# Transposing each pixel of x1 once into a DRAM scratch, and loading every band's sources from it

## The chip, the cores and the metric

The program runs on all 8 cores of one Trainium2 chip. Each core computes two of the 16 images, with no exchange between cores. The metric is the device time of the slowest core, in microseconds (us). The engines named here are TensorE (PE in the profile, its weight loads PEld), VectorE (DVE), ScalarE (ACT), GpSimd (POOL) and SyncE (SP), which issues every transfer of this kernel.

## The reference, cut to what matters

An image is 128 channels of 56 x 56 pixels, in float32. Two blocks follow each other; the change is in the second.

```
x = x + L0(_gn(x))        # a mixing block; its result is called x1 below, once normalised by _gn
x = x + L1(_gn(x))        # a deformable 3 x 3 convolution, group norm, relu

offset = conv3x3(x1, offset_w) + offset_b               # 18 channels: dy, dx of each of 9 taps
py = base_y + dy ; px = base_x + dx                     # where tap k of pixel (h, w) samples
samp = bilinear(x1 at (py, px)), zero outside the image # 4 corners, per tap
out[o, h, w] = sum over k, c of samp[k, h, w, c] * weight[o, c, k]
```

## The kernel before

**Deformable convolution as matrix multiplications.** The image is cut into 10 x 10 tiles of output pixels (`TILES` = 10, 5 x 5 pixels, 8 at the edges). What a tile can sample lies in a window of 11 x 11 source pixels (`WIN` = 11, `SRC` = 121). A row of ten tiles is a band; there are 20 bands (`BANDS`), ten for each image, taken in the order `ORDER`. For a band `g` and a tap, PE spreads the offsets over the 121 source positions (`hats`, L1631), ACT takes distances and a hat function (L998, L1002), DVE multiplies (L1335) and cuts at zero (L1345; ACT does it, L1008, in the first four bands). That gives `S`, the bilinear weights, 121 rows by pixels. PE then multiplies a tile's sources `gT` (121 source pixels by 128 channels) by `S` (`samples`, L1592), ACT copies the result to `sampled` (L976), and PE multiplies it by the nine taps' weights (`convolution`, L1603).

**Sources of a band.** Each of the ten windows of a band is brought into `gT` in three steps: POOL copies the 11 x 11 window out of the padded image into `win` (`windows`, L845), PE transposes it (`transposes`, L1614, a matrix multiplication by the identity), DVE copies the transposed pixels from PSUM to `gT` (`sources`, L1355). Four windows go together, so a band has three groups, of 4, 4 and 2. Windows overlap, so a pixel is transposed about four times over the bands of an image. `gT` has one buffer: a group of band g is copied to it when the samples of band g - 1 have read the tiles.

**Order of the work.** One list, `ORDER_OF_WORK`, gives the order on all compute engines; every engine walks it and runs its part, in order. The deformable part is a loop of steps `(g, t)`, g from 0 to 20, t from 0 to 9. Step g makes the weights `S` of band g, samples band g - 1, and convolves band g - 2. What runs beside it is put at fixed places: in steps 0 to 3 the last taps of the first block of image 1 (`tap`), in steps 4 to 7 the rest of its first block, in steps 7 to 9 its offset convolution (`off`, L1576), later the end of image 0. Before step 0 stands the offset convolution of image 0, 18 pieces (`off`, 0), mixed with taps of image 1.

**PSUM banks.** Eight banks: 0 to 3 for hats, 4 and 5 (and 7 in some steps) a ring for samples and convolutions, 6 and 7 for the source transposes, the small matmuls and the taps of image 1.

**SP's queue.** SP issues in the order of its own program and waits in it: loads, the staged copies of the first block (L754), then per image the constant coordinates (`load_coords`, L759) and the offsets (`move_offsets`, L767, 12 transfers and then 9), and the stores of the output (L774). Hats of the first band of an image wait for the offsets of the rows it needs; the third band needs all.

Of the kernel before, what the change touches and what calls it, by code (L numbers as in the profile page):

```python
# [25 lines left out]
C = 128  # L26
CORES = 8
IMAGES = 2
# [41 lines left out]
WIN_GROUPS = -(-TILES // WIN_TILES)  # L70
SLOW_GROUPS = SLOW_CHUNKS // WIN_TILES

# [28 lines left out]
def band_of(g):  # L101

    return ORDER[g % TILES]
# [7 lines left out]
WIN_AT = (4, 7, TAPS)  # L111


def window_read_at(g):

    return WIN_AT if g < CHUNKS - EARLY else (5, 8, TAPS)


WINDOWS_AT = (0, 3, 6)


# [80 lines left out]
def work_order():  # L202
# [129 lines left out]
def bank_uses():  # L332
# [13 lines left out]
    def side(s):  # L346
        i, beside_deform[0] = beside_deform[0], beside_deform[0] + 1
        return 6 + i % 2 if s < CHUNKS - EARLY else 6

    def ring(use):  # L350


        free = CHUNKS - EARLY <= step < CHUNKS - EARLY + 3 or step > CHUNKS - EARLY + 6
        banks = (4, 5, 7) if free and use[0] == "sample" else (4, 5)
# [4 lines left out]
    for stage, *at in ORDER_OF_WORK:  # L359
# [10 lines left out]
        elif stage == "tap":  # L370
# [4 lines left out]
            else:  # L375
                take(("tap", n, u), u % 4 if step is None else side(step))
        elif stage == "off" and at[2] == 0:
            take(("off", *at[:2]), 4 + at[1] if at[0] == 0 else 7)
        elif stage == "step":
# [13 lines left out]
            if step < BANDS and t in WIN_AT:  # L393
                take(("sources", step * WIN_GROUPS + WIN_AT.index(t)), side(step))
# [16 lines left out]
def build(nc, dram):  # L411
    x_d, out_d = dram["x"], dram["out"]
    ctx = ExitStack()
    with ctx:
# [10 lines left out]
        gsel = sb("gsel_sb", [C, C])  # L425
        ones = sb("ones_sb", [C, C])
        ke_w = sb("ke_w_sb", [STAGED, QUARTERS, COLS, QUARTER])
        c1_w = sb("c1_w_sb", [C, C])
        em1_w = sb("em1_w_sb", [C, 2, C])
        em2_w = sb("em2_w_sb", [C, TAPS * KGROUPS])  # L430
        em2_hi = sb("em2_hi", [C, TAPS * KGROUPS], F32R)
        em2_lo = sb("em2_lo", [C, TAPS * KGROUPS], F32R)
# [61 lines left out]
        gT = sb("gT", [SRC, TILES, C])  # L494
        win = sb("win", [C, 2, WIN_TILES * SRC])


        x_of = x_0, x_1
# [26 lines left out]
        slow_S = gT[0:SLOW_SRC].rearrange("p j c -> p (j c)")[:, 0:2 * CPX].rearrange("p (a q) -> p a q", a=2)  # L525
# [82 lines left out]
        win_copied = sem("win_copied")  # L608
        win_mm = sem("win_mm")
        win_read = sem("win_read")  # L610
# [58 lines left out]

        def group(k):  # L670
            return range(WIN_TILES * k, min(WIN_TILES * (k + 1), TILES))
# [60 lines left out]
        def _(sp):  # L732
# [28 lines left out]
            def move_offsets(n, parts, R):  # L761

                for i, cs in enumerate(OFF_ROUNDS):
                    sp.wait_ge(off_ready.sem, off_ready.value(n, i + 1))
                    for j, c in enumerate(cs):
                        for a in range(3):
                            sp.dma_start(R[a * REP:a * REP + OFFCH, c * CPX:(c + 1) * CPX], parts[j * REP:j * REP + OFFCH, a, i, :]  # L767
                                         ).then_inc(off_moved[c].sem, 16)
# [27 lines left out]
            with sp.If(sp.value_load(flag_i[0:1, 0:1], min_val=0, max_val=C) > 0):  # L796
                sp.dma_start(sel[:, :, 0:SLOW_SRC], dram["slow_sel"]).then_inc(slow_in.sem, 16)
                for m in range(IMAGES):
                    move_offsets(IMAGES + m, parts_of[0], R_of[0])
# [5 lines left out]
        def _(pool):  # L805
# [28 lines left out]
            def windows(g, k):  # L834

                w = WIN_GROUPS * g + k
                d, s = divmod(g, TILES)
                if s == 0 and k == 0:
                    pool.wait_ge(xp1_ready.sem, xp1_ready.value(d + 1, 0))
                if w >= 2:  # L840
                    pool.wait_ge(win_mm.sem, w - 1)
                y, x = 1 + TSTEP * ORDER[s], 1 + TSTEP * WIN_TILES * k
                take_wait(w)
                for j in range(len(group(k))):
                    last = pool.tensor_copy(  # L845
                        win[:, w % 2, j * SRC:(j + 1) * SRC].rearrange("p (r w) -> p r w", w=WIN),
                        xp1_of[d][:, y:y + WIN, x + TSTEP * j:x + TSTEP * j + WIN])
                last.then_inc(win_copied.sem, 1)

# [15 lines left out]
            for stage_name, *at in ORDER_OF_WORK:  # L865
# [16 lines left out]
                elif stage_name == "step":  # L882
                    g, t = at
                    if g < BANDS and t in WINDOWS_AT:
                        windows(g, WINDOWS_AT.index(t))

# [20 lines left out]
        def _(act):  # L907
# [55 lines left out]
            def offsets_first(n, i, place, parts):  # L963
# [3 lines left out]
                                     bias=vec("offset_b", rows)).then_inc(off_hi.sem, 1)  # L967

# [64 lines left out]
            for stage_name, *at in ORDER_OF_WORK:  # L1033
# [16 lines left out]
                elif stage_name == "off_split":  # L1050
                    offsets_first(*at, bank[BANKS[("off", *at)][0][0]], parts_of[at[0]])
                elif stage_name == "step":
# [36 lines left out]
        def _(dve):  # L1089
# [257 lines left out]
            def sources(g, k):  # L1347
                w = WIN_GROUPS * g + k
                tiles = group(k)
                place = bank[BANKS["sources", w][0][0]]  # L1350
# [464 lines left out]
```

## Time and profile before

| | us |
|---|---|
| median of 3 runs (561.64 to 562.95) | 562.09 |
| the profiled execution, its own time | 562.64 |
| its span on the slowest core, from the first to the last instruction | 560.9 |
| spans of the other cores | 558.1 to 559.7 |
| PE busy in that span | 488.7 (87%) |
| DVE busy | 362.8 (65%) |
| ACT busy | 347.0 (62%) |
| POOL busy | 191.5 (34%) |

The profile is of one execution, on the slowest core. Its own time is 0.55 us above the median and 1.7 us above its span (562.64 - 560.9, what lies around the instructions). The deformable steps fill 213.7 to about 526 us of the span: steps are cut below where PE starts the first hats of a step. Busy times of PE are of pipelined matmuls: one starts before the last has ended, so what a matmul costs is read from start to start.

### The profile page before, as it was taken

The page shows a single profiled execution, that of the slowest core. Times are in us where ns is not written, and L with a number is a line of the kernel's source. Part 1 is how long each engine was busy: PE and PEld are TensorE (multiplying, and loading weights), DVE is VectorE, ACT ScalarE, POOL GpSimd, SP SyncE. Part 2 cuts the span into 40 slices and gives each one's busy share as a digit, 9 for nine tenths or more (in the row PEclk, how much of TensorE's full clock was granted, in tenths as well). Part 3 has the DMA queues.
Part 4 walks back from the last instruction along what each step waited for, and adds up shares of the span by engine and source line. Part 5 has one row for each costly group of instructions (what it writes and reads, how often), then busy time and mean ns, then how long its engine had stood idle before and what let it go on. Part 6 is the DMA issues. An engine that isn't in the chain of part 4 may idle for free.

```text
span 560.9 us, 7920 instructions; the slowest of 8 cores (558.1 to 560.9 us)
## 1 busy us (share of the span) xinstructions
PE 488.7 (87%) x2512; PEld 313.0 (56%) x2512; DVE 362.8 (65%) x815; ACT 347.0 (62%) x805; POOL 191.5 (34%) x404
## 2 busy tenths in 40 slices
PE   0598999999576997899999999999998999999980
PEld 0343334555375344567666674555676767877660
DVE  3402377999877789977656986534566666666414
ACT  1265523343131015999888986756898999999623
POOL 1000004686763177656333633212221443222000
PEclk9999999999976997999999999999999999999995
DMA  8566634050000000000000000000000002000003
GB/s 238 151 148 160 153 80 114 23 117 29 5 1 2 2 13 12 1 3 0 1 0 2 0 2 3 2 14 6 6 1 1 1 1 116 2 0 2 0 1 119
DMA packets 10406, 21.46 MB, mean 38 GB/s; under 512 B 3189, under 2 KB 5257, under 8 KB 10232
## 3 DMA queue, kind: packets, MB, share of 16 engines
q1 hardware_dynamic: 10360, 20.89, 14.3%
q8 instruction: 23, 0.38, 0.3%
q14 instruction: 23, 0.19, 0.1%
HBM read 5.27 MB, written 3.21 MB: 15 GB/s over the span
## 4 chain that ended last, share of the span: by engine, by line
PE 53%; ACT 15%; DVE 13%; issue 8%; SPq 5%; DMA 2%; POOL 2%; ACTq 0%; POOLq 0%; DVEq 0%
PE pair L1592 10%; PE pair L1603 9%; PE pair L1631 6%; PE pair L1576 6%; ACT pair L998 6%; SPq L754 5%; PE pair L1559 4%; PE pair L1523 4%; PE pair L1560 3%; ACT S L1002 3%; ACT sampled L976 3%; PE pair L1614 3%; DVE x L1275 2%; DVE S L1335 2%; DMA x<-in_x 2%
## 5 line engine op out<-in xcount | busy, mean ns | idle before, releaser
L998 ACT ACTIVATE pair<-pair 121x560 f32<-121x560 f32 (+1 forms) x180 | 125.1, 695 | 31.3 <-PE pair L1631 30.6
L1335 DVE SCALAR_TENSOR_TENSOR S<-pair,S 121x280 f32<-121x280 f32 (+1 forms) x180 | 86.5, 481 | 72.4 <-ACT S L1002 70.8
L1592 PE MATMUL pair<-S,gT 121*128 121x225 f32 (+3 forms) x416 | 131.5, 400 | 1.4 <-DVE S L1345 0.5
L1603 PE MATMUL pair<-sampled,def_w 128*128 128x280 f32 (+2 forms) x378 | 123.3, 414 | 0.9 <-ACT sampled L976 0.9
L976 ACT ACTIVATE sampled<-pair 128x225 f32<-128x225 f32 (+2 forms) x208 | 84.8, 409 | 14.6 <-PE pair L1592 13.5
L1226 DVE SCALAR_TENSOR_TENSOR xp<-pair,gw,vp 128x448 f32<-128x448 f32 x119 | 77.7, 676 | 12.0 <-PE pair L1560 10.8
L1002 ACT ACTIVATE S<-pair 121x280 f32<-121x280 f32 (+1 forms) x180 | 79.8, 443 | 0.1
L1603 PEld LDWEIGHTS pair<-sampled,def_w 128*128 128x128 f32 x378 | 69.3, 189 | 15.5 <-ACT sampled L976 2.1
L1592 PEld LDWEIGHTS pair<-S,gT 121*128 121x128 f32 x416 | 67.7, 190 | 16.1 <-ACT sampled L976 6.1
L832 POOL TENSOR_TENSOR y_im<-y_im,xp 128x448 f32<-128x448 f32 x42 | 45.3, 1079 | 47.3 <-DVE xp L1232 41.6
L832 POOL TENSOR_TENSOR xp<-xp 128x448 f32<-128x448 f32 x42 | 46.0, 1096 | 31.3 <-DVE xp L1232 27.3
L1345 DVE TENSOR_SCALAR S<-S 121x280 f32<-121x280 f32 (+1 forms) x144 | 54.1, 376 | 0.0
L845 POOL COPY win<-xp 128x121 f32<-128x121 f32 x200 | 51.7, 299 | 0.0
L1631 PE MATMUL pair<-R,sel 101*121 101x280 bf16 (+1 forms) x180 | 42.0, 316 | 8.3 <-DVE S L1335 7.7
L816 POOL TENSOR_TENSOR rstd<-var,half_neg 128x1 f32<-128x1 f32 x8 | 4.4, 549 | 122.1 <-DVE var L1126 122.1
L1355 DVE COPY gT<-pair 121x512 f32<-121x512 f32 (+1 forms) x60 | 35.7, 595 | 15.5 <-PE pair L1614 12.8
L821 POOL TENSOR_TENSOR idle<-half_neg 128x1 f32<-128x1 f32 x60 | 12.7, 211 | 91.1 <-PE pair L1614 90.9
L1631 PE MATMUL pair<-y_im,sel 101*121 101x280 bf16 (+1 forms) x180 | 39.7, 302 | 2.7 <-DVE S L1335 1.9
L1631 PEld LDWEIGHTS pair<-R,sel 101*121 101x121 bf16 x180 | 20.1, 136 | 35.4 <-DVE S L1335 25.1
L1523 PE MATMUL pair<-stage,ke_w_sb 96*32 96x448 f32 x336 | 36.8, 545 | 2.4 <-DMA stage<-xp 2.4
L1614 PEld LDWEIGHTS pair<-ident,win 128*121 128x121 f32 x200 | 30.6, 186 | 12.4 <-DVE gT L1355 4.2
L1576 PE MATMUL pair<-xp,off_w 128*32 128x448 f32 x252 | 34.4, 551 | 0.6 <-DVE xp L1298 0.6
(155 smaller groups left out, 672.0 us busy)
## 6 DMA issues: line engine op xcount, KB each, us to landing
stage<-xp SPq DMA_DIRECT2D x48, 130.2 KB, 2.4
stage<-xp SPq DMA_DIRECT2D x72, 72.2 KB, 2.1
x<-in_x SPq DMA_DIRECT2D x2, 896.0 KB, 6.7
out<-d_im SPq DMA_DIRECT2D x1, 1568.0 KB, 5.4
x<-in_x SPq DMA_DIRECT2D x2, 672.0 KB, 8.3
out<-vp SPq DMA_DIRECT2D x3, 448.0 KB, 3.7
def_w<-in_def_w SPq DMA_DIRECT2D x1, 576.0 KB
sel<-in_sel SPq DMA_DIRECT2D x1, 429.6 KB
```

The lines of the kernel that those rows point to most:

```text
L832: pool.tensor_tensor(y, y, prod(n, (c * ADDS + j) % PROD_SLOTS), ALU.add).then_inc(added.sem, 1)
L976: nc.scalar.activation(samples_of(i)[:, t0:t0 + nt, at:at + n], src, ACT.Copy, scale=1.0 if i < ACT_CUTS else -1.0).then_inc(slot_read.sem, 1)
L998: nc.scalar.activation(both, both, ACT.Abs).then_inc(ax_ready.sem, 1)
L1002: nc.scalar.activation(s_tap(q), bank[2 * (q % 2)][0:SRC, 0:columns(q // TAPS)], ACT.Relu, scale=-1.0, bias=1.0).then_inc(hx_ready.sem, 1)
L1226: nc.vector.scalar_tensor_tensor(to, rows3(place[:, 0:CPX]), gw[:, 1, t:t + 1], shifted(vp_of[n], t, c), ALU.add, ALU.mult).then_inc(prod_ ...
L1335: nc.vector.scalar_tensor_tensor(to, bank[2 * (q % 2) + 1][0:SRC, 0:columns(q // TAPS)], -1.0, to, ALU.add, ALU.mult).then_inc(p_ready.sem, 1)
L1345: nc.vector.tensor_scalar(to, to, 0.0, None, ALU.min).then_inc(s_ready.sem, 1)
L1523: last = mm(place[i * QUARTER:(i + 1) * QUARTER, 0:CPX], ke_w[:, i, row, :], seen, start=row == 0, stop=row == COLS - 1)
L1576: last = mm(place[j * REP:(j + 1) * REP, 0:CPX], off_w[:, t, :], shifted(x, t, c), start=t == 0, stop=t == TAPS - 1)
L1592: mm(bank[BANKS["sample", i, k][0][0]][:, 0:nt * SIZE[b] * SIZE[j]], gT[:, j, :], s_of(i)[:, t0:t0 + nt, :, START[j]:START[j] + SIZE[j]], ...
L1603: last = mm(bank[BANKS["conv", i, p][0][0]][:, 0:n], def_w[:, t, :], samples_of(i)[:, t, at:at + n], start=t == 0, stop=t == TAPS - 1)
L1631: got = mm(bank[2 * (q % 2) + 1 - a][0:SRC, 0:n], sel[:, a * TAPS + tap_q, :], R_of[d][:, at:at + n], start=True, stop=True)
```

## The change

x1 of an image is transposed once, pixel by pixel. Seven groups (`PIX_GROUPS`) of four transposes, each of 116 pixels (two rows of the padded image, `PIX_SRC`), go from PE to PSUM bank 6, are copied to SBUF by ACT (image 0) or DVE (image 1), and are stored by SP in a DRAM scratch `pixels`, one row of 128 channels (512 bytes) to a pixel. For image 0 the groups stand beside the offset convolution ahead of step 0, for image 1 in steps 7 and 8. Each band's sources are then loaded by SP from that scratch with eleven transfers, one for each column of the window (`load_sources`), into one of two buffers `gT_0` and `gT_1`; the load of band g waits for the samples of band g - 2, and its samples wait for the load. POOL's window copies, PE's window transposes and DVE's source copies are gone. The bank that those had is given to the ring in some steps. To make room, `gT_1` lies where weights of the first block were.

```diff
+        if BESIDE_OFF <= u < BESIDE_OFF + PIX_GROUPS:
+            out += [("pixels", 0, u - BESIDE_OFF)]
...
+    for k in range(PIX_GROUPS):
+        at(done + 3 + (k + 7) // TAPS, (k + 7) % TAPS, ("pixels", 1, k))
...
+            def store_pixels(n):
+
+                for k in range(PIX_GROUPS):
+                    sp.wait_ge(pix_read.sem, pix_read.value(n, k + 1))
+                    first = k * WIN_TILES * PIX_SRC
+                    sp.dma_start(dram["pixels"][n, first:first + WIN_TILES * PIX_SRC, :].rearrange("(u p) c -> p u c", u=WIN_TILES),
+                                 pixels(n, k)).then_inc(pix_stored.sem, 16)
+
+            def load_sources(g):
+
+                d, s = divmod(g, TILES)
+                if s == 0:
+                    sp.wait_ge(pix_stored.sem, pix_stored.value(d + 1, 0))
+
+                if g >= 2:
+                    sp.wait_ge(slot_mm.sem, SLOT["sample", g - 2, last_piece(band_of(g - 2), TILES - 1)] + 1)
+                y = TSTEP * ORDER[s]
+                image = dram["pixels"][d].rearrange("(h w) c -> h w c", w=PADW)
+                for wx in range(WIN):
+                    sp.dma_start(gT_of[g % 2][wx:SRC:WIN, :, :], image[y:y + WIN, 1 + wx:1 + wx + TSTEP * (TILES - 1) + 1:TSTEP, :]
+                                 ).then_inc(sources_in[g % 2].sem, 16)
...
-            for n in range(IMAGES):
-                load_coords(n)
-                move_offsets(n, parts_of[n], R_of[n])
+            load_coords(0)
+            store_pixels(0)
+            move_offsets(0, 0, parts_of[0], R_of[0])
+            load_sources(0)
+            move_offsets(0, 1, parts_of[0], R_of[0])
+            for g in range(1, BANDS):
+                if g == CHUNKS - EARLY + 4:
+                    load_coords(1)
+                    store_pixels(1)
+                if g == CHUNKS - EARLY + 5:
+                    move_offsets(1, 0, parts_of[1], R_of[1])
+                load_sources(g)
+                if g == CHUNKS - EARLY + 5:
+                    move_offsets(1, 1, parts_of[1], R_of[1])
...
-                pe.wait_ge(win_read.sem, WIN_GROUPS * i + j // WIN_TILES + 1)
-                mm(bank[BANKS["sample", i, k][0][0]][:, 0:nt * SIZE[b] * SIZE[j]], gT[:, j, :],
+                if k == 0:
+                    pe.wait_ge(sources_in[i % 2].sem, sources_in[i % 2].value(i // 2 + 1, 0))
+                mm(bank[BANKS["sample", i, k][0][0]][:, 0:nt * SIZE[b] * SIZE[j]], gT_of[i % 2][:, j, :],
...
-            def transposes(g, k):
...
+            def pixels_first(n, k):
+                bank_free("pixels", n, k)
+                if k == 0:
+                    pe.wait_ge(xp1_ready.sem, xp1_ready.value(n + 1, 0))
+                place = bank[BANKS["pixels", n, k][0][0]]
+                for u in range(WIN_TILES):
+                    at = PADW + PIX_SRC * (WIN_TILES * k + u)
+                    last = nc.tensor.transpose(place[0:PIX_SRC, C * u:C * (u + 1)],
+                                               xp1_of[n][:].rearrange("p h w -> p (h w)")[:, at:at + PIX_SRC], ident[:])
+                last.then_inc(pix_mm.sem, 1)
```

**SP's queue behind the staged copies, before the change** (`R` and `y_im` hold the offsets of image 0 and 1 for the hats):

```order
L759 DMA R<-in_coords 5x3136
L767 DMA R<-d_im 18x448 x21
L759 DMA y_im<-in_coords 5x3136
L767 DMA y_im<-y_im 18x448 x21
L774 DMA out<-d_im 128x3136
```

The same stretch of the changed kernel (`pixels` is the scratch; `sampled`, `vp` and `k_im` hold the transposed pixels until they are stored):

```order
L766 DMA R<-in_coords 5x3136
L781 DMA pixels<-sampled 116x4x128 x7
L773 DMA R<-d_im 18x448 x12
L795 DMA gT<-pixels 11x10x128 x11
L773 DMA R<-d_im 18x448 x9
L795 DMA gT<-pixels 11x10x128 x77
L766 DMA y_im<-in_coords 5x3136
L781 DMA pixels<-vp 116x4x128 x6
L781 DMA pixels<-k_im 116x4x128
L795 DMA gT<-pixels 11x10x128 x11
L773 DMA y_im<-y_im 18x448 x12
L795 DMA gT<-pixels 11x10x128 x11
```

The first twelve offset moves of image 0 now stand behind its seven stores, and the sources of band 8 (the eleven loads behind the store from `k_im`) behind the seven stores of image 1. The offsets of image 1 stand between loads: twelve moves between the sources of bands 8 and 9, and nine, which follow these rows, between those of bands 9 and 10.

**PE in step 16, before the change**, around the second group of window transposes (L1614):

```order
L1631 MATMUL pair<-y_im,sel 121x280 x2
L1592 MATMUL pair<-S,gT 128x225
L1603 MATMUL pair<-sampled,def_w 128x280
L1614 MATMUL pair<-ident,win 121x128 x4
L1631 MATMUL pair<-y_im,sel 121x280 x2
L1592 MATMUL pair<-S,gT 128x225
L1603 MATMUL pair<-sampled,def_w 128x280
```

In the changed kernel the same taps of the step read:

```order
L1656 MATMUL pair<-y_im,sel 121x280 x2
L1616 MATMUL pair<-S,gT 128x225
L1627 MATMUL pair<-sampled,def_w 128x280
L1656 MATMUL pair<-y_im,sel 121x280 x2
L1616 MATMUL pair<-S,gT 128x225
L1627 MATMUL pair<-sampled,def_w 128x280
```

The four transposes between the convolution and the next hats are gone, and nothing stands in their place; the same holds for all three groups of a step.

**PE in step 8, before the change**, two taps with the offset convolution of image 1 (L1576) and one group of window transposes:

```order
L1631 MATMUL pair<-R,sel 121x448 x2
L1592 MATMUL pair<-S,gT 128x225
L1603 MATMUL pair<-sampled,def_w 128x280
L1576 MATMUL pair<-xp,off_w 32x448 x4
L1631 MATMUL pair<-R,sel 121x448 x2
L1592 MATMUL pair<-S,gT 128x225
L1603 MATMUL pair<-sampled,def_w 128x280
L1614 MATMUL pair<-ident,win 121x128 x4
L1576 MATMUL pair<-xp,off_w 32x448 x4
```

In the changed kernel, two taps of the same step:

```order
L1656 MATMUL pair<-R,sel 121x448 x2
L1616 MATMUL pair<-S,gT 128x225
L1627 MATMUL pair<-sampled,def_w 128x280
L1639 MATMUL pair<-ident,xp 116x128 x4
L1599 MATMUL pair<-xp,off_w 32x448 x4
L1656 MATMUL pair<-R,sel 121x448 x2
L1616 MATMUL pair<-S,gT 128x225
L1627 MATMUL pair<-sampled,def_w 128x280
L1639 MATMUL pair<-ident,xp 116x128 x4
L1599 MATMUL pair<-xp,off_w 32x448 x4
```

A group of pixel transposes (L1639) stands in each of the first five taps of step 8, ahead of the offset convolution of that tap; two more stand in the last two taps of step 7.

## Rows read from the trace of the kernel before

**Rows 1.** The page's first part: busy us, share of the span, instructions.

```profile
PE 488.7 (87%) x2512; PEld 313.0 (56%) x2512; DVE 362.8 (65%) x815; ACT 347.0 (62%) x805; POOL 191.5 (34%) x404
```

**Rows 2.** Busy time by stretch: offset stage, then steps 0, 1, 8, 10, 13, 16.

```profile
core 4: us, PE busy (x) PEld busy (x) DVE busy (x) ACT busy (x) POOL busy (x), PEclk, DMA share, GB/s
...
187.36:201.10 13.74, 13.71 (x82) 6.10 (x82) 10.70 (x17) 1.11 (x2) 6.41 (x6) 1.00 0.01 1
201.10:213.70 12.60, 12.60 (x69) 5.05 (x67) 11.78 (x19) 1.65 (x5) 8.90 (x9) 1.00 0.07 15
213.70:229.88 16.18, 11.66 (x49) 7.70 (x49) 15.57 (x28) 12.59 (x31) 10.78 (x21) 0.79 0.04 10
229.88:243.62 13.74, 12.53 (x68) 9.49 (x67) 12.11 (x24) 13.69 (x39) 9.95 (x21) 1.00 0.00 1
...
344.35:365.40 21.05, 20.42 (x123) 11.30 (x121) 11.59 (x24) 15.61 (x33) 4.62 (x15) 1.00 0.01 3
...
388.46:403.92 15.46, 15.36 (x72) 10.28 (x71) 8.95 (x27) 12.43 (x33) 3.84 (x17) 1.00 0.04 10
...
433.02:447.94 14.92, 14.77 (x72) 10.67 (x71) 9.07 (x22) 14.32 (x36) 6.46 (x16) 1.00 0.00 1
...
475.15:487.09 11.94, 11.94 (x68) 9.69 (x67) 8.04 (x22) 11.14 (x32) 3.01 (x13) 1.00 0.00 1
```

**Rows 3.** Timeline in step 16: start, duration, engine, line, operation, idle before.

```profile
480.52 0.64 PE L1603 MATMUL pair<-sampled,def_w 128*128 128x280 f32 x2
...
480.99 0.60 PE L1614 MATMUL pair<-ident,win 128*121 128x128 f32 x4
481.09 0.41 ACT L1002 ACTIVATE S<-pair 121x280 f32<-121x280 f32 x1
...
481.43 0.40 PE L1631 MATMUL pair<-y_im,sel 101*121 101x280 bf16 x2
...
481.87 0.62 ACT L998 ACTIVATE pair<-pair 121x560 f32<-121x560 f32 x1 [0.37 <-PE pair L1631]
```

**Rows 4.** Instructions by line and shape: count, busy us, mean ns, idle before.

```profile
L1614 PE MATMUL pair<-ident,win 128*121 128x128 f32 x200 | 32.5, 277 | 1.6 <-DVE gT L1355 1.3 <-POOL win L845 0.2
...
L1355 DVE COPY gT<-pair 121x512 f32<-121x512 f32 x40 | 27.2, 680 | 3.6 <-PE pair L1592 2.4 <-PE pair L1614 1.0
```

**Rows 5.** SP's issues by line: min/median/max ns; staged copies' time to landing.

```profile
L767 SPq DMA_DIRECT2D y_im<-y_im x21: 697/697/1105, 361.9 to 394.0; - x21
...
L754 SPq DMA_DIRECT2D stage<-xp x120: 507/591/1669, 16.5 to 120.0; - x120
...
DMA to landing us min/median/max: 2.0/2.1/3.5
```

**Rows 6.** SP's timeline, 119 to 131 us: start and duration of an issue.

```profile
121.75 0.33 SPq L785 DMA_DIRECT2D sel<-in_sel  x1
122.13 7.29 SPq L785 DMA_DIRECT2D slow_bias<-in_slow_bias  x1
```

**Rows 7.** DMA packets, 130.6 to 139.4 us: `sel`, 101 rows.

```profile
DMA packets 53, 0.23 MB, mean 26 GB/s; under 512 B 0, under 2 KB 0, under 8 KB 53
...
q1 hardware_dynamic: 53, 0.23, 6.4%
```

**Rows 8.** DMA packets, 200.9 to 211.2 us: twelve moves of 18 rows.

```profile
DMA packets 324, 0.19 MB, mean 19 GB/s; under 512 B 108, under 2 KB 324, under 8 KB 324
...
q1 hardware_dynamic: 324, 0.19, 8.1%
```

**Rows 9.** DMA packets, 1.7 to 2.2 us: loads in 512-byte rows.

```profile
DMA packets 143, 0.07 MB, mean 131 GB/s; under 512 B 15, under 2 KB 143, under 8 KB 143
...
q1 hardware_dynamic: 143, 0.07, 45.4%
```

**Rows 10.** DMA packets, 467 to 472.2 us: the store of image 0.

```profile
DMA packets 143, 1.61 MB, mean 309 GB/s; under 512 B 15, under 2 KB 15, under 8 KB 15
...
q1 hardware_dynamic: 143, 1.61, 74.7%
```

More of the change, by code:

```diff
@@ L347, in side @@
         i, beside_deform[0] = beside_deform[0], beside_deform[0] + 1
-        return 6 + i % 2 if s < CHUNKS - EARLY else 6
+        return 6 + i % 2
     def ring(use):
-        free = CHUNKS - EARLY <= step < CHUNKS - EARLY + 3 or step > CHUNKS - EARLY + 6
-        banks = (4, 5, 7) if free and use[0] == "sample" else (4, 5)
+        done = CHUNKS - EARLY
+        banks = (4, 5)
+        if use[0] == "sample":
+            banks += (6,) if done <= step < done + 3 or step > done + 4 else ()
+            banks += (7,) if done <= step < done + 3 or step > done + 6 else ()
         b = min((b for b in banks if b not in held), key=lambda b: taken.get(b, -1))
@@ L376, in bank_uses @@
                 take(("tap", n, u), u % 4 if step is None else side(step))
+        elif stage == "pixels":
+            take((stage, *at), 6)
         elif stage == "off" and at[2] == 0:
@@ L967, in offsets_first, with read_pixels @@
                                      bias=vec("offset_b", rows)).then_inc(off_hi.sem, 1)
+            def read_pixels(n, k):
+                act.wait_ge(pix_mm.sem, pix_mm.value(n, k + 1))
+                nc.scalar.activation(pixels(n, k), bank[BANKS["pixels", n, k][0][0]][0:PIX_SRC, :].rearrange(
+                    "p (u c) -> p u c", c=C), ACT.Copy).then_inc(pix_read.sem, 1)
             def read_sample(i, k):
@@ L1051, in _ @@
                     offsets_first(*at, bank[BANKS[("off", *at)][0][0]], parts_of[at[0]])
+                elif stage_name == "pixels" and at[0] == 0:
+                    read_pixels(*at)
                 elif stage_name == "step":
@@ L1372, in step @@
                     cut(q - 1)
-                if g < BANDS and t in window_read_at(g):
-                    sources(g, window_read_at(g).index(t))
                 if t == STATS_AT and g >= 3:
@@ L1413, in _ @@
                     x1_scale(*at, SMALL["x1_mean", at[0]], ROOT[here])
+                elif stage_name == "pixels" and at[0]:
+                    read_pixels(*at)
                 elif stage_name == "off_split":
@@ L1486, in bank_free @@
                         pe.wait_ge(p_ready.sem, at[0] + 1)
-                    elif kind == "sources":
-                        pe.wait_ge(win_read.sem, at[0] + 1)
+                    elif kind == "pixels":
+                        pe.wait_ge(pix_read.sem, pix_read.value(at[0], at[1] + 1))
                     else:
@@ L1606, in convolution @@
                     last.then_inc(slot_mm.sem, 1)
-            def transposes(g, k):
-                w = WIN_GROUPS * g + k
-                bank_free("sources", w)
-                pe.wait_ge(win_copied.sem, w + 1)
-                place = bank[BANKS["sources", w][0][0]]
-                for j in range(len(group(k))):
-                    last = nc.tensor.transpose(place[0:SRC, C * j:C * (j + 1)], win[:, w % 2, SRC * j:SRC * (j + 1)],
-                                               ident[:])
-                last.then_inc(win_mm.sem, 1)
+            def pixels_first(n, k):
[8 more added lines that the diff above has]
+                last.then_inc(pix_mm.sem, 1)
             def step(g, t):
@@ L1809 @@
             for n, v in shapes.items()}
+    dram["pixels"] = nc.dram_tensor("pixels", (IMAGES, HW * PADW, C), F32, kind="Internal").ap()
     dram["out"] = nc.dram_tensor("out", (IMAGES, C, PIX), F32, kind="ExternalOutput").ap()
```

100 lines of the change are left out of this document (39 added, 61 removed).

## The prediction, made before the changed kernel was run

> **What bounds the kernel now.** I read the page's totals first: PE is busy 87% of the span, DVE 65%, ACT 62% [rows 1]. That is an average over stages, so I cut the span where PE starts the first hats of each step and read busy times stretch by stretch [rows 2]. The reader is to see, per step, which column fills the stretch. Three kinds stand out. In step 16 PE fills all 11.94 us and ACT 11.14; steps 11, 15 and 17 look alike, with ACT idle 0.8 to 0.86. In step 10 PE is full too (15.36 of 15.46) and ACT has 3 us free; steps 3, 4, 9, 14 and 19 are of that kind, with ACT idle 1.0 or more. In step 1 ACT fills 13.69 of 13.74; steps 2 and 18 are such. In step 0 DVE is full (15.57 of 16.18, the waits at its start included). In steps 5, 6, 12 and 13 nobody is full (step 13: PE 14.77, ACT 14.32 of 14.92). The timeline of step 16 shows what a group of window transposes costs there: the hats behind it start 0.44 us after its first transpose (481.43 - 480.99), and ACT, which otherwise runs back to back, is idle for 0.37 us and released by those hats [rows 3]. The totals by line give the counts [rows 4].
>
> **What the change removes.** 200 window transposes, 10 to a band at 0.11 us from start to start (0.44 / 4, [rows 3]): 1.1 us of PE in each step. DVE loses 60 copies, two of 0.68 us to a band and one of 0.42, about 1.4 us a step when they follow each other [rows 4]. POOL's copies go too; that I cost at nothing, since POOL is idle half of every step or more [rows 2] and loses only waiting. A step can give back the 1.1 us only until the next engine is full.
> - Steps 3, 4, 9, 10, 14, 19: 1.1 each, 6.6.
> - Steps 11, 15, 16, 17: until ACT is full, 0.8 to 0.86 each, 3.3.
> - Steps 1, 2, 18: 0.1 together.
> - Steps 5, 6, 12, 13: about half, 2.3 (0 to 4.4).
> - Step 0: DVE's 1.4 less what else it waits for, 1.2.
> - Step 7 loses its 1.1 and gains two new groups of 0.44: 0.2. Step 8 loses 1.1 and gains five, 2.2: it becomes 1.1 longer, 22.15.
>
> Together 12.6 us less. Bounds: 9 (the last two kinds give nothing) to 16 (all of the 1.1 everywhere but steps 1 and 2).
>
> **What it adds ahead of step 0.** Seven groups of transposes, 0.44 each, between the pieces of the offset convolution. PE is full from 187.36 to 213.70 [rows 2], so they cost 3.1. ACT's seven reads of a bank (0.65 each) lie where ACT is busy 1.1 of 13.7 us: nothing.
>
> **How many DMA engines a transfer uses.** Twelve moves of 18 rows left 108 packets under 512 bytes, nine to a move [rows 8]; a store of 128 rows left 15 or 16 [rows 10]; `sel`, 101 rows, kept 6.4% of 16 engines busy, one engine [rows 7]. Each is the largest divisor of the row count not above 16, counting those small packets as one to an engine. The store of 116 rows would so use four engines with 116 packets of 512 bytes on each, the load of 11 rows eleven engines with ten.
>
> **How long a packet takes.** No row has a 512-byte store. Loads of 512-byte rows: 45.4% of 16 engines over 0.5 us for 128 of them, 28 ns at most [rows 9]. Stores of 12.5 KB rows: 74.7% of 16 x 5.2 us for 128, 486 ns, by size 20 ns for 512 bytes [rows 10]. Moves of 896 bytes: 8.1% of 16 x 10.3 us for 216, 62 ns [rows 8]. Bounds 20 and 62; I take 27, as size and one end are those of rows 9. A store then takes 116 x 27 = 3.1 us on its four engines, and seven of them 21.9 us.
>
> **Is SP held?** After `sel` had put 101 packets on one engine, SP's next issue took 7.29 us [rows 6], some 44 packets at 0.166 us (53 in 8.8 us, [rows 7]). So I let an issue behind such a transfer wait until about 64 packets are left, 1.7 us before the end of the stores.
>
> **Image 0.** The first group ends on PE at about 188.4, ACT's read, as long as L998's 0.62 [rows 3], at 189.1; its store's packets start at 190.4, for which I take 1.3 of the 2.1 us from issue to landing [rows 5]. The stores follow each other faster (every 2.0 + 0.44; 82 matmuls in 13.74 us, twelve to a piece, [rows 2]) than they drain (3.1), so the last ends at 212.3 and SP is free at 210.6. The offsets that step 0 needs are the first six moves, 0.74 apart (0.70 long [rows 5], 0.05 between issues [rows 6]): the last begins at 214.3 and lands 2.1 later, at 216.4. PE gets to these hats at 213.7 + 3.1 = 216.8. Nothing waits, but the cover is 0.4 us plus about 1.3 that DVE is late there: at 30 ns a packet it is gone. The loads for bands 0 and 1 then have all of steps 0 and 1.
>
> **Image 1.** I count from the start of step 8. Its taps take about 2.3 us (21.05 / 9, [rows 2]), 0.44 more with pixels; the seventh group, ahead of the fifth tap's offset matmuls, ends at 12.8, its store is issued at 13.6. The first group, two taps before the step, ends at -4.3, so the first packets start at -2.2; the last end at 19.7 (21.9 later), SP is free at 18.0. Only then come the eleven loads of band 8. One issue I take at 0.74, as a move's [rows 5] (bounds 0.63, the staged copies', and 1.1, the longest of a move): the last begins at 25.4 and lands 2.0 later, at 27.4. PE wants these sources at the start of step 9, 22.15 + 0.3. It waits **5.0 us**. Behind that wait on PE stand the convolution of band 7, the hats of the next taps and the rest of the offset convolution, and ACT and DVE live on them, so nothing hides it. In the stretch where PE waited for DVE at the start of step 0, the granted clock was 0.79 [rows 2], about 6.8 us at the lower of the two levels (1.2 against 2.4 GHz); for the same after this wait I add 1.5.
>
> Then nine moves (6.7 us) stand ahead of the loads of band 10, whose samples start step 11. In the old kernel the last of them began at 394.0, so the first at 388.1 [rows 5], 0.4 ahead of step 10 [rows 2]; 6.7 + 7.4 + 2.0 = 16.1 from there is 15.7 into a step 10 of 14.4 (15.46 - 1.1), needed 0.3 into step 11: 1.0 late, 1.2 with the gaps between.
>
> **All other bands.** The load of band g waits for the last sample of band g - 2, at the start of step g, and is needed at the start of step g + 1: 7.4 + 2.0 + a little = 9.7 against 11.1 in the shortest step. Covered; the cover ends at 0.87 us an issue.
>
> **The sum.** -12.6 + 3.1 + 5.0 + 1.5 + 1.2 = -1.8. The profiled execution took 562.64, so 560.8; it lies 0.55 above the median, so **560.3** for the median. A measurement of this kernel tells about 0.2% (1.1 us) from no change; this is 0.3% faster.
>
> **Rivals.**
> 1. The stores' packets are slow and both images wait. At 35 ns, image 1 waits 748 x 8 ns = 6.0 us longer (the 812 packets less the 64) and image 0 starts to wait, (35 - 30) x 748 = 3.7: about 570. At 62 ns it is 610. For it: rows 8 has 62 ns for a larger packet. Against it: rows 9 and 10. It decides from 30 ns. Slower; 22%.
> 2. SP is not held and PE's wait is short: the loads go out at 14.3, land at 23.7, 1.3 late, without a lower clock: 560.3 - 5.2 = 555. For it: one row alone shows SP held, and with a transfer on one engine. Faster; 22%.
> 3. The loads don't keep up. If an issue of 110 rows takes 1.2 us, a band needs 14.3, and steps 11, 15, 16, 17 last that instead of about 11.2; with the later landings in steps 9 and 11 that is near 580. If each waited for the landing of the last, 2.1 us, it would be 23 us a band and over 700. Against it: the staged copies, of 72 KB, were issued every 0.63 us and landed 2.1 us later [rows 5]. Slower; 8%.
> 4. The steps don't give back the 1.1 us, since ACT and PE are nearly equally full: half of 12.6 is gone, 566. Against it: ACT is idle behind every group [rows 3]. Slower; 8%.
>
> The Trainium skill (DMA: Bandwidth & Descriptors, Rules for kernel authors) advises against this change: transfers under 64 KB pay mostly overhead, and small ones are to be made into one large one; these loads are of 55 KB. That is rival 3; the trace agrees with the overhead (2.1 us for a small transfer) and not with its being paid one after the other. By that page's fit (Anatomy of one DMA: about 2.0 us and 1 us for each 436 KB), an estimate for eleven in a row is 23 us a band.
>
> **How the numbers follow.** My forecast has 40%: within it, faster 27, same 8, slower 5 (its terms are good to some 3 us). With the rivals: faster 27 + 22 = 49%; same 8 + 2 (edges of rivals 1 and 4) = 10%; slower 41%. The range leaves out 2 in 10: below, rival 2 with all of the 16 us, 552; above, stores at about 40 ns, 577. The forecast's own range is 557 to 564.
>
> **What would show it.** PE and DVE without the removed lines, step 16 at about 11.1 us with ACT near full; seven 0.44 us groups ahead of step 0 and its start at about 217; one PE wait of some 5 us on a load at the start of step 9, the other loads landing before their step; SP's issues of loads near 0.74, and the first load of band 8 delayed to 4 us behind the last pixel read. It is wrong if a 512-byte store packet takes over 30 ns, if PE waits for loads in plain steps, or if the plain steps stay at 12.

## The result, and the profile after

The changed kernel takes 564.41 us (median of 17 runs, 563.15 at the lowest) against 562.85 of the kernel before in the same series: ratio 1.0032, 95% interval 1.0023 to 1.0042. It is 0.3% **slower**, where 0.3% faster was forecast. Ratios, here and below, leave out the executions in which the cores of a die ran at a lower clock, one of 17 on either side here.

The page's first lines, to be held against [rows 1]:

```profile
span 562.6 us, 7257 instructions; the slowest of 8 cores (560.0 to 562.6 us)
...
PE 482.9 (86%) x2368; PEld 296.6 (53%) x2368; DVE 333.6 (59%) x762; ACT 348.5 (62%) x812; POOL 131.8 (23%) x144
```

PE lost 5.8 us of busy time, DVE 29, POOL 60, and the span grew by 1.7 us. So PE's idle time grew, by 7.5 us. Where it did is seen when the span is cut at the same places as in [rows 2], where PE starts the first hats of a step. First the two steps of the kernel before that were not shown there, steps 9 and 11 (columns as in [rows 2]):

```profile
365.40:388.46 23.06, 22.93 (x118) 11.25 (x117) 9.19 (x23) 13.80 (x34) 3.86 (x12) 1.00 0.03 7
...
403.92:416.01 12.09, 12.09 (x68) 9.77 (x67) 8.11 (x22) 11.23 (x32) 3.00 (x13) 1.00 0.00 1
```

Then the changed kernel: the offset stage, steps 0, 1, 8, 9, 10, 11, 13 and 16.

```profile
187.36:216.85 29.49, 29.30 (x177) 14.64 (x177) 21.43 (x36) 6.68 (x13) 15.43 (x15) 1.00 0.22 63
216.85:232.45 15.60, 11.84 (x40) 7.70 (x38) 13.81 (x25) 12.18 (x30) 7.82 (x8) 0.60 0.17 49
232.45:246.69 14.24, 12.60 (x58) 8.73 (x58) 11.17 (x21) 13.84 (x39) 7.29 (x8) 0.96 0.16 46
343.50:366.07 22.57, 21.90 (x131) 12.32 (x130) 12.89 (x26) 15.60 (x32) 1.62 (x2) 1.00 0.29 84
366.07:395.32 29.25, 24.70 (x107) 11.12 (x106) 7.18 (x20) 13.99 (x33) 1.43 (x2) 0.88 0.14 39
395.32:409.45 14.13, 13.98 (x61) 9.02 (x60) 7.26 (x24) 12.02 (x31) 0.38 (x1) 1.00 0.14 37
409.45:426.38 16.93, 12.79 (x57) 9.66 (x56) 6.50 (x19) 11.51 (x32) 0.00 (x0) 0.90 0.19 53
...
441.68:456.24 14.56, 14.09 (x62) 9.34 (x62) 7.97 (x21) 14.56 (x40) 3.40 (x3) 1.00 0.16 44
481.37:492.45 11.08, 11.03 (x57) 8.15 (x56) 6.32 (x19) 11.00 (x33) 0.00 (x0) 1.00 0.21 58
```

Two rows stand out. Step 9 went from 23.06 to 29.25 us and step 11 from 12.09 to 16.93, and in both PE's busy time is 4 to 5 us short of the stretch and the granted clock (the figure behind POOL's) is under 1. It is under 1 in steps 0 and 1 too, which together take 0.1 us less than before. Nearly everywhere else the steps are shorter: step 16 by 0.86 us, with ACT full as foreseen, step 10 by 1.33, step 13 by 0.36. In the whole span PE waits twice for the loads of the sources, 8.7 us in all, and its timeline shows where (the wait stands in brackets):

```profile
371.00 1.41 PE L1616 MATMUL pair<-S,gT 121*128 121x320 f32 x2 [4.53 <-DMA gT<-pixels]
```

```profile
413.99 0.92 PE L1616 MATMUL pair<-S,gT 121*128 121x360 f32 x2 [4.14 <-DMA gT<-pixels]
```

One wait was forecast, 5.0 us at the start of step 9, and it is there with 4.53. The other, 4.14 us in step 11, had been forecast with 1.2. Behind each the granted clock is low. Two more stretches show it, the 9.0 us behind the first wait and the rest of step 11 behind the second:

```profile
371.00:380.00 9.00, 8.99 (x31) 4.03 (x34) 1.68 (x5) 3.38 (x8) 0.00 (x0) 0.66 0.08 21
414.50:426.38 11.88, 11.88 (x54) 9.09 (x53) 6.05 (x18) 10.01 (x27) 0.00 (x0) 0.86 0.16 45
```

PE is full in both. At a mean clock of 0.66 (6.1 of 9.0 us at 1.2 GHz, the lower of the two levels) it does 0.34 x 9.00 = 3.1 us of work less than at full clock, and 0.14 x 11.88 = 1.7 us less in the second.

What SP did ahead of the two waits is in its timeline (start, duration, issues merged), and in the chain that ended last, where each piece is followed back to what released it. First step 9, the timeline and then the chain:

```profile
357.17 0.68 SPq L781 DMA_DIRECT2D pixels<-k_im  x1
357.90 11.29 SPq L795 DMA_DIRECT2D gT<-pixels  x11
```

```profile
360.96 0.04 issue
361.01 0.79 SPq L795
...
368.41 2.46 DMA gT<-pixels
370.87 0.14 issue
371.00 1.41 PE pair L1616 x2
```

Then step 11, in the same two views:

```profile
395.72 6.71 SPq L773 DMA_DIRECT2D y_im<-y_im  x9
```

```profile
402.55 0.82 SPq L795
...
410.00 0.78 SPq L795
410.78 0.04 issue
410.82 3.04 DMA gT<-pixels
413.85 0.14 issue
413.99 0.54 PE pair L1616
```

Eleven issues take 9.0 us when nothing holds them (0.78 and 0.04 between two, the first two a little longer), so 2.3 of the 11.29 us ahead of step 9 are SP being held behind the stores: the first issue runs from 357.90 to 360.96. Ahead of step 11 nothing holds it from the first move on: nine moves and eleven loads simply stand in one queue, 15.1 us from the first move to the last load's start, and 3.17 us more until PE has its sources. The first move itself comes no sooner because SP waited 8.4 us for POOL to write the offsets (L733).

### The profile page after: what moved, and what is told of

It reads as the page before. It is cut to its first block, busy times and chain, and to the rows that moved or that the text cites. A ratio compares the mean times of both kernels' runs of the same rounds, so it can differ in the third digit from the quotient of the medians.

```text
span 562.6 us, 7257 instructions; the slowest of 8 cores (560.0 to 562.6 us)
## 1 busy us (share of the span) xinstructions
PE 482.9 (86%) x2368; PEld 296.6 (53%) x2368; DVE 333.6 (59%) x762; ACT 348.5 (62%) x812; POOL 131.8 (23%) x144
## 4 chain that ended last, share of the span: by engine, by line
PE 46%; ACT 17%; issue 16%; DVE 10%; SPq 5%; DMA 3%; POOL 1%; ACTq 0%; POOLq 0%; DVEq 0%
PE pair L1616 7%; ACT pair L1024 6%; PE pair L1627 6%; PE pair L1599 6%; PE pair L1546 6%; PE pair L1582 4%; PE pair L1656 4%; ACT sampled L1002 3%; PE pair L1583 3%; ACT S L1028 3%; SPq L795 3%; PE pair L1518 2%; PE pair L1561 2%; DVE x L1303 2%; PE pair L1562 1%
## 5 line engine op out<-in xcount | busy, mean ns | idle before, releaser
L1616 PE MATMUL pair<-S,gT 121*128 121x225 f32 (+3 forms) x416 | 134.0, 406 | 11.0 <-DMA gT<-pixels 8.7
L1024 ACT ACTIVATE pair<-pair 121x560 f32<-121x560 f32 (+1 forms) x180 | 126.5, 703 | 26.0 <-PE pair L1656 25.1
L1627 PE MATMUL pair<-sampled,def_w 128*128 128x280 f32 (+2 forms) x378 | 125.4, 421 | 0.7 <-ACT sampled L1002 0.7
L1002 ACT ACTIVATE sampled<-pair 128x225 f32<-128x225 f32 (+2 forms) x208 | 86.3, 417 | 23.0 <-PE pair L1616 22.1
L1656 PE MATMUL pair<-R,sel 101*121 101x280 bf16 (+1 forms) x180 | 43.8, 327 | 9.6 <-DVE S L1363 8.7
L1373 DVE TENSOR_SCALAR S<-S 121x280 f32<-121x280 f32 (+1 forms) x144 | 51.2, 363 | 0.0
L1656 PEld LDWEIGHTS pair<-y_im,sel 101*121 101x121 bf16 x180 | 20.1, 135 | 31.2 <-DVE S L1363 22.8
L1582 PE MATMUL pair<-h_im,inv_hi 128*128 128x448 f32 x63 | 33.1, 525 | 0.8 <-issue 0.8
L1582 PE MATMUL pair<-h,inv_hi 128*128 128x448 f32 x63 | 29.1, 462 | 0.7 <-DVE xp L1254 0.5
L1522 PE MATMUL pair<-mv,pair_avg 128*128 128x3 f32 x12 | 2.6, 286 | 30.1 <-DVE mv L1143 30.1
```

Of the source, the lines that this page charges most:

```text
L1002: nc.scalar.activation(samples_of(i)[:, t0:t0 + nt, at:at + n], src, ACT.Copy, scale=1.0 if i < ACT_CUTS else -1.0).then_inc(slot_read.sem, 1)
L1024: nc.scalar.activation(both, both, ACT.Abs).then_inc(ax_ready.sem, 1)
L1582: mm(place, inv_hi[:, TAP_ORDER[p], :], chunk(h_of[n], c), start=True, stop=False)
L1616: mm(bank[BANKS["sample", i, k][0][0]][:, 0:nt * SIZE[b] * SIZE[j]], gT_of[i % 2][:, j, :], s_of(i)[:, t0:t0 + nt, :, START[j]:START[j] + ...
L1627: last = mm(bank[BANKS["conv", i, p][0][0]][:, 0:n], def_w[:, t, :], samples_of(i)[:, t, at:at + n], start=t == 0, stop=t == TAPS - 1)
L1656: got = mm(bank[2 * (q % 2) + 1 - a][0:SRC, 0:n], sel[:, a * TAPS + tap_q, :], R_of[d][:, at:at + n], start=True, stop=True)
```

## Experiments

Each was run beside the kernel before on the same chip; a ratio is to that kernel, and the changed kernel's is 1.0032. The kernel before took between 561.76 and 562.85 us in these series, so versions of different series are compared by their ratios.

### Band 8's loads between the stores

Band 8 belongs to image 0; its loads need nothing of image 1's stores, which stand ahead of them only by the order of SP's program.

```diff
                 if g == CHUNKS - EARLY + 4:
                     load_coords(1)
-                    store_pixels(1)
+                    store_pixels(1, range(2))
...
                 load_sources(g)
+                if g == CHUNKS - EARLY + 4:
+                    store_pixels(1, range(2, PIX_GROUPS))
```

> The eleven loads of band 8 go out after the second store of image 1's pixels instead of after the seventh; nothing else moves. Theory A (the place in SP's queue makes the wait): the 4.5 us that PE waits at the start of step 9 go, and so does what the low clock behind it costs (0.66 of full speed over 9.0 us, 3.1 us): 564.4 - 7.6 = 556.8 us; the wait of 4.1 us in step 11 stays. Rival B (SP is full, and the wait only moves): the five stores behind the loads and then the offsets of image 1 and band 9's loads come that much later, and a wait of similar size appears at step 10; 562 to 565 us.

Measured 557.77 us, ratio 0.9925 (0.9913 to 0.9938): by the ratios 6.0 us less than the changed kernel, where 7.6 had been expected. Steps 9 and 11 of this kernel:

```profile
365.84:387.55 21.71, 21.69 (x108) 9.84 (x107) 7.19 (x20) 13.81 (x33) 1.44 (x2) 1.00 0.20 57
401.68:419.18 17.50, 13.54 (x57) 10.14 (x56) 6.50 (x19) 11.51 (x32) 0.00 (x0) 0.80 0.18 51
```

Step 9 is 7.54 us shorter than in the changed kernel, 4.53 of wait and 3.0 of clock, which is at 1.00; step 11 keeps its wait (4.0 us), is 0.57 us longer and has its clock at 0.80. The span of the profiled execution is 7.4 us shorter (555.2), nearer to theory A than the ratio is, and nothing new waits in step 10. Rival B is out.

### Band 10's loads ahead of the second offset round

```diff
                 load_sources(g)
-                if g == CHUNKS - EARLY + 5:
+                if g == CHUNKS - EARLY + 6:
                     move_offsets(1, 1, parts_of[1], R_of[1])
```

> The eleven loads of band 10 go out ahead of the nine moves of image 1's second offset round; nothing else moves. Theory A: the 4.1 us wait in step 11 goes and the low clock behind it (0.86 over 11.9 us, 1.7 us): 5.8 us; but the nine moves now stand ahead of band 11's loads, whose last begins about 24 us behind step 10's start and lands 2.6 later, some 1 us late for step 12: 559.5 us. The wait in step 9 stays. Rival B (the wait only moves): PE waits 4 us or more for band 11's loads or for the moved offsets at step 12; 563 to 565 us.

Measured 559.40 us, ratio 0.9953 (0.9934 to 0.9971). Steps 9, 11 and 12:

```profile
365.35:394.72 29.37, 24.40 (x108) 11.07 (x106) 7.18 (x20) 14.03 (x33) 1.43 (x2) 0.88 0.14 40
408.85:420.08 11.23, 11.18 (x57) 8.23 (x56) 6.40 (x19) 11.18 (x32) 0.00 (x0) 1.00 0.19 54
420.08:436.35 16.27, 13.34 (x59) 9.26 (x58) 9.63 (x28) 14.34 (x33) 0.55 (x1) 1.00 0.16 46
```

Step 11 is at 11.23 us with PE full and the clock at 1.00, 5.70 less than 16.93; step 12 pays 1 us of it back (16.27 against 15.30), since band 11's loads now stand behind the nine moves. That too was expected, and step 9 is unchanged. The wait in step 12 is 1.3 us long, and behind this one the clock stays at 1.00.

### Both

> Both of the other two edits. Theory A: 564.4 - 7.6 - 5.8, and about 1.1 us late for band 11's sources at step 12: 552 us, under both kernels. Rival B (SP is full over steps 8 to 12, so the sum of the waits stays): 558 us or more.

Measured 552.46 us, ratio 0.9840 (0.9825 to 0.9856): the two gains add up, 6.0 and 4.4 us by the ratios against 10.8 together, and the kernel is 1.6% under the kernel before. The one wait of PE on sources that is left (total, times, longest) is that of step 12:

```profile
PE pair L1618 <- DMA gT<-pixels: 1.2, 1, 1.2
```

### The removal alone

The kernel before with the windows of band 0 alone: `windows`, `sources` and `transposes` are called for `g == 0` only, and the waits on them end at band 0's three groups. So this kernel leaves out the sources of all later bands, whose samples are taken from those of band 0; it shows what the removed work is worth and nothing else.

```diff
-                if g < BANDS and t in WIN_AT:
+                if g == 0 and t in WIN_AT:
                     transposes(g, WIN_AT.index(t))
```

> The kernel before, with the window copies, transposes and source copies done for band 0 alone; every later band samples from band 0's windows, so this part of the computation is left out. No stores and no loads are added. It shows what the removed work alone is worth. Theory A (the prediction's terms): 14.5 us less (the twelve terms of the steps without step 0's, and 1.1 each in steps 7 and 8), 548 us; from the step lengths of the changed kernel it would be about 17 us, 546 us. Rival (the steps are held by ACT, and part of what the changed kernel's steps gained is from the ring's added bank): half, 555 us.

Measured 547.65 us, ratio 0.9748 (0.9736 to 0.9761), 14.1 us less than the kernel before; from the first to the last instruction of the slowest core, the median of the same runs fell by 15.25 us. Steps 11, 12 and 16:

```profile
395.74:406.96 11.22, 11.18 (x57) 8.23 (x56) 6.40 (x19) 11.14 (x32) 0.00 (x0) 1.00 0.01 2
406.96:422.26 15.30, 13.36 (x60) 9.20 (x58) 9.65 (x28) 14.26 (x32) 0.55 (x1) 1.00 0.00 0
462.25:473.34 11.09, 11.04 (x58) 8.15 (x57) 6.32 (x19) 11.01 (x33) 0.00 (x0) 1.00 0.00 1
```

These are the changed kernel's lengths of the same steps where it does not wait (11.23 with band 10's loads early, 15.30 and 11.08), although the ring has no added bank here and no load runs beside them. So the steps do give back what was forecast (14.5 us for the same terms), the gain is the removed work's, and in these steps the loads cost nothing but their lateness. Rival 4 of the forecast is out, and the added bank is not what made the steps shorter.

### Stores on sixteen DMA engines

```diff
-                    sp.dma_start(dram["pixels"][n, first:first + WIN_TILES * PIX_SRC, :].rearrange("(u p) c -> p u c", u=WIN_TILES),
-                                 pixels(n, k)).then_inc(pix_stored.sem, 16)
+                    to = dram["pixels"][n, first:first + WIN_TILES * PIX_SRC, :].rearrange("(u p) c -> p u c", u=WIN_TILES)
+                    for rows in slice(0, SLOW_SRC), slice(SLOW_SRC, PIX_SRC):
+                        sp.dma_start(to[rows], pixels(n, k)[rows]).then_inc(pix_stored.sem, 16)
```

(`SLOW_SRC` is 112 and `PIX_SRC` 116.)

> The changed kernel with each store of 116 rows cut in two, of 112 rows and of 4; the order of SP's queue stays. Theory A (a transfer uses the largest divisor of its rows up to 16, and SP is held by packets that are still to be moved): 112 rows use sixteen engines with 28 packets each, 0.8 us at 27 ns instead of 3.1, so the first load of band 8 is no longer held for 3.07 us; all eleven go out 2.5 to 3 us earlier, the wait in step 9 falls from 4.5 to about 1.8 us and the low clock behind it to a third: 559.5 to 561 us. The wait in step 11 stays at 4.1. Rival B (the engines follow from the four pixels of a row, not from the 116 rows, or SP is held for another reason): the hold and 564.4 us stay.

Measured 561.42 us, ratio 0.9987 (0.9977 to 0.9998), 0.4 us above the range expected. SP's timeline where the loads of band 8 begin:

```profile
356.19 0.77 SPq L783 DMA_DIRECT2D pixels<-k_im  x2
357.01 9.02 SPq L796 DMA_DIRECT2D gT<-pixels  x11
```

The hold is gone: 9.02 us for eleven issues against 11.29. The number of engines shows in the small packets, which the forecast counts as one to an engine of a transfer. These are the packets between 345 and 357 us, of the changed kernel and of this one:

```profile
DMA packets 1949, 1.01 MB, mean 84 GB/s; under 512 B 17, under 2 KB 1948, under 8 KB 1948
```

```profile
DMA packets 1940, 0.97 MB, mean 81 GB/s; under 512 B 80, under 2 KB 1939, under 8 KB 1939
```

A store is 464 packets of 512 bytes, so the larger packets are those of 4.2 and 4.0 stores. That makes four small ones to a store of 116 rows, and twenty to the pair of 112 and 4: sixteen and four. The wait in step 9 is 2.4 us, 0.6 more than expected, the step takes 25.83 us instead of 29.25, and step 11 keeps its wait of 4.1 us. So it was the packets of the stores on four engines that held SP, as the forecast had it, and rival 2 of the forecast is out. The profiled execution has one more wait of PE for a load, 0.8 us between 480 and 500 us, which the changed kernel's does not have; why is open.

### Ten loads to a band instead of eleven

On the kernel with both early loads:

```diff
-                for wx in range(WIN):
-                    sp.dma_start(gT_of[g % 2][wx:SRC:WIN, :, :], image[y:y + WIN, 1 + wx:1 + wx + TSTEP * (TILES - 1) + 1:TSTEP, :]
+                for j in range(TILES):
+                    sp.dma_start(gT_of[g % 2][:, j, :], image[y:y + WIN, 1 + TSTEP * j:1 + TSTEP * j + WIN, :]
                                  ).then_inc(sources_in[g % 2].sem, 16)
```

> The kernel with band 8's and band 10's loads early, its loads cut the other way: ten transfers to a band, one for each window, of 11 runs of 5632 bytes, instead of eleven of 110 runs of 512 bytes. Theory A (an issue costs 0.78 us and 0.04 between two whatever it carries): ten take 8.2 us instead of 9.0, and the wait of 1.2 us for band 11's sources in step 12 falls to 0.4: 551.6 us. Rival B (the cost of an issue follows its packets): if a run is one packet, under 0.75 us each and no wait at all, 551.2; if it is eleven, 0.85 each and the wait stays, 552.5.

Measured 551.40 us, ratio 0.9816 (0.9791 to 0.9840), 10.5 us under the kernel before. SP's timeline of band 11's loads, and step 12:

```profile
402.76 8.14 SPq L795 DMA_DIRECT2D gT<-pixels  x10
```

```profile
412.98:428.27 15.29, 13.38 (x59) 9.26 (x58) 9.64 (x28) 14.17 (x32) 0.55 (x1) 1.00 0.14 42
```

Ten issues take 8.14 us, 0.81 each: of these two ways to cut a band's sources, the cost goes by the transfer. Step 12 takes 15.29 us and no longer waits, where a wait of 0.4 us had been expected to stay. The ratio's interval touches that of the kernel with eleven loads (0.9825 to 0.9856), so the gain over it is seen in the step and only just in the time. No complete version that was run is measurably faster.

### Two attempts at step 0 that gained nothing

In step 0 the changed kernel's clock is 0.60, and the step gave back 0.6 us instead of the 1.2 forecast. One kernel fills the first wait in that step, 2.1 us, with work that nobody needs (`at(0, 0, ("keep_clock", 9, 4))`, nine matmuls into a free bank); the other moves five of image 0's seven pixel groups into the step, first in bank 6 and then in banks 4 and 5. Both stand on the version above, the second with the cut stores too.

```diff
+    for k in range(FIRST_PIXELS, PIX_GROUPS):
+        at(0, k - FIRST_PIXELS, ("pixels", 0, k))
...
-        if BESIDE_OFF <= u < BESIDE_OFF + PIX_GROUPS:
+        if BESIDE_OFF <= u < BESIDE_OFF + FIRST_PIXELS:
```

> The kernel with early loads and ten loads to a band, with nine matmuls that compute nothing needed (1.7 us) put where PE waits 2.1 us for the first product of step 0; behind that wait the granted clock was 0.50 over 11.7 us with PE busy in 10.6 of them. Theory A (the wait lowers the clock, and the clock is why step 0 gave back 0.6 us and not 1.2): the clock stays near 1.0, the taps beside the hats come sooner, step 0 falls from 15.6 to about 14.2 and step 1 from 14.4 to 13.6: 549.4 us. Rival B (step 0 is bounded by DVE, busy 13.8 of it, whatever the clock): 551.4 us, or a few tenths more for the added matmuls.

> The kernel with early loads, ten loads to a band and the stores cut in two, and five of the seven pixel groups of image 0 moved from the offset convolution (where PE is full) into the first half of step 0, where PE is idle 3.8 us of 15.6; band 0's sources need the first two groups alone. Theory A (PE's idle time in step 0 hides them): 5 times 0.44, 2.2 us less than the kernel it is made from, 549.5 us. Rival B (step 0 is a chain of hats, ACT and DVE, and five reads of 0.65 us on ACT and the transposes lengthen it by 2 to 3 us): 551.5 to 552.5 us.

> The kernel of late_groups with the five moved groups in PSUM banks 4 and 5, which nothing else uses in step 0, instead of bank 6, which the taps use. Theory A (late_groups was slow because the taps in bank 6 waited 2.5 us for ACT's reads and DVE for the taps): those waits go, step 0 takes 16 to 16.8 us instead of 19.3: 551 to 551.7 us, and below that if the clock stays up. Rival B (ACT's five reads and the transposes lengthen the chain by themselves): 553 us or more.

Measured: 551.43 us, ratio 0.9808 (0.9790 to 0.9825) with the filled wait; 554.01, 0.9852 (0.9831 to 0.9874) with the groups in bank 6; 551.80, 0.9811 (0.9791 to 0.9830) in banks 4 and 5. The first and the last can't be told from 0.9816; the middle one is above both times that had been expected for it. Steps 0 and 1 of the version that the first was made from, and then with the filled wait:

```profile
216.55:232.15 15.60, 11.84 (x40) 7.69 (x38) 13.81 (x25) 12.18 (x30) 7.82 (x8) 0.61 0.18 50
232.15:246.53 14.38, 12.69 (x57) 8.77 (x57) 11.13 (x21) 13.84 (x39) 7.32 (x8) 0.95 0.16 46
```

```profile
215.66:230.90 15.24, 12.01 (x58) 8.28 (x56) 13.72 (x25) 12.09 (x30) 7.84 (x8) 0.79 0.18 51
230.90:246.10 15.20, 13.60 (x57) 9.68 (x57) 11.14 (x21) 13.92 (x38) 7.14 (x8) 0.87 0.16 45
```

The clock rises to 0.79 in step 0 and falls to 0.87 in step 1; the two steps together go from 29.98 to 30.44 us. Over these two steps PE's waits for DVE's products, the filled one left out, go from 2.6 to 4.0 us: with a faster clock PE only reaches its next wait for DVE sooner. Theory A of that run is wrong: the clock is not what holds step 0. In the kernel with bank 6, PE's taps waited 2.5 us for ACT's reads of that bank, and DVE for the taps:

```profile
PE pair L1591 <- ACT sampled L1001: 2.5, 3, 1.0
```

With the other banks this wait is gone and step 0 takes 16.57 us instead of 19.31. It starts at 214.46 instead of 216.55, so the offset stage did give the 2.1 us; step 0 is 1.0 longer than without the groups (15.60) and step 1 0.4, and of the 0.7 us that are left the median shows nothing.

## Why the prediction was wrong

The forecast's sum beside the spans of the two profiled executions (steps cut as in [rows 2]):

| term | forecast, us | measured, us |
|---|---|---|
| offset stage, seven groups | +3.1 | +3.15 |
| all steps but 8, 9 and 11 | -11.8 | -14.0 |
| step 8, five groups | +1.1 | +1.5 |
| step 9: own gain, wait, low clock | -1.1 + 5.0 + 1.5 | +6.2 = -1.35 + 4.5 + 3.0 |
| step 11: own gain, wait | -0.8 + 1.2 | +4.8 = -0.87 + 4.1 + 1.6 |
| sum | -1.8 | +1.7 |

(The second row is the difference of the spans, +1.7, less the others; a step's own gain is its length in the two kernels with early loads against that of before.)

**The step that failed is the term for band 10 in step 11**, "1.0 late, 1.2 with the gaps between". It measured 5.7 us, and its 4.5 us more turn the sign. Its mechanism was right, nine moves and eleven loads in one queue against a step 10 of 14 us, but it was a small difference of two long sums, near 16 and 15 us, and nearly every part was a little short. From the 1.0 to the 4.14 us of the wait:
- An issue of a load was priced as that of a move, 0.74; it is 0.82, so the eleventh starts 8.3 us behind the first and not 7.4 (0.9).
- The landing was priced at 2.0 from staged copies [rows 5]; from the last issue's start to PE it is 2.59 us in step 9 and 3.17 in step 11 (1.2).
- The first move starts 0.4 us behind step 10's start, not 0.4 ahead of it (0.8), and step 10 is 0.2 shorter than forecast.

The low clock behind that wait, 1.6 us, was not charged at all, although the forecast charged it behind the other. For a wait of about 1 us that is borne out, by step 12 of the kernel with band 10's loads early; for 4.14 us it is not.

The first two items are errors of one kind: 0.08 us on an issue is nothing where a load has 1 to 8 us of cover, and is 0.9 us where twenty issues stand in line. The bounds had been given (0.63 to 1.1) and were not carried to this place. None of the three signs of being wrong that the forecast named came true: it failed at a place that it had priced and not put in doubt.

**Right.** Hats of step 0 start at 216.85 (216.8 forecast), with no wait for image 0's stores or offsets. A store packet lasts 27 ns, as forecast: between 350 and 354 us, while stores run, 663 packets keep 28.3% of 16 engines busy. That is more than four engines can be, so packets overlap a little: at 84 GB/s one follows another every 24 ns on each of four.

```profile
DMA packets 663, 0.34 MB, mean 84 GB/s; under 512 B 5, under 2 KB 663, under 8 KB 663
...
q1 hardware_dynamic: 663, 0.34, 28.3%
```

SP is held by them, and comes free 17.5 us into step 8 (343.50 to 360.96); 18.0 was forecast. By then about 2,960 of the stores' 3,248 packets have been moved, so that some 70 are left to each of four engines, where 64 had been taken (101 less the 44 of the forecast's own working would be 57). All other bands' loads come in time. Window transposes were worth what their count said: the removal alone gave 14.1 us against 14.5.

**Right in part by luck.** The wait in step 9 is 0.5 us from its forecast, but its parts cancel: SP came free 0.5 us early and PE wanted the sources 0.5 us late, while the landing took 0.6 us more.

**Wrong without consequence.** Step 9's low clock costs 3.0 us, twice the 1.5, for which the forecast shows no working; the 6.8 us at half speed that it had read would have been 3.4 us of work. The steps gave 2.2 us more than forecast, most of it in steps 5, 6, 12 and 13, where half had been assumed (3.4 against 2.3), in step 18 (0.9 against nothing) and behind the last step's start (1.9 for 1.1). Step 1, full with ACT before, became 0.5 us longer. Step 0 gave 0.6 us of its 1.2, although DVE's busy time in it fell by 1.76 us and not by the 1.4 that the forecast took; [rows 4] have 1.78 (two of 0.68 and one of 0.42).

Rival 3 was the Trainium skill's advice against transfers under 64 KB (DMA: Bandwidth & Descriptors, Rules for kernel authors). The loads do not each pay their landing of 2 to 3 us in turn: eleven take 9.0 us of SP and one landing. But what is paid in turn, 0.82 us an issue, is just what loses the change its gain. By the fit of the Trainium skill (DMA: Bandwidth & Descriptors, Anatomy of one DMA) eleven in a row would be 23 us, an estimate; that section gives the fit for transfers that GpSimd issues, and these are issued by SP. Here the advice holds for the queue, at about 0.4 of that price.

## What to carry to other kernels

Many small transfers were cheap for the engines here and dear for the queue that issues them, so list every transfer of the queue in order with its issue time, and compare each load's last landing with the moment it is needed, above all where a batch of other transfers stands ahead. When such a wait appears, look first at the order: here two edits that move loads ahead of stores and offsets that nobody needs yet turned 0.3% slower into 1.6% faster; ten transfers instead of eleven then measured 1.8%, a step at the edge of what the runs tell apart. Where a forecast is a small difference of two long sums, price each part from its own bounds, and look for a low clock behind every long wait of PE (waits of 4.1 and 4.5 us had one here, one of 1.3 us had none).

## What the runs showed of the hardware that was not expected

- SP is held also by transfers on four engines: 2.3 us here, and not at all with the same stores cut into 112 and 4 rows; 116 rows gave 4 engines, 112 rows 16. By the Trainium skill (DMA: Bandwidth & Descriptors, Why a DMA increments its semaphore by 16 and not by 1) a transfer runs on the largest number of engines up to 16 that divides the slowest dimension of both its sides; the runs agree.
- The PE wait of 4.5 us cost 3.0 us more behind it, at a mean clock of 0.66 for 9 us; that of 4.1 us cost 1.6. So the two waits cost 7.5 and 5.7 us.
- The issue of a load costs 0.82 us for 110 runs of 512 bytes and 0.81 for 11 runs of 5632, that of a move of 18 rows 0.74. These three differ by no more than 0.08.
- From the last issue to PE it takes 2.59 us in step 9 and 3.17 in step 11. Why the second is longer stays open; no run was made for it.
